# First node pass of a two-layer graph network: another order and other lags in each engine's walk

### Which function is being tuned?

```python
h = relu(layernorm(x))
x = x + gat(h, edge_index, W, att_src, att_dst, bias)     # layer 0: attention over edges and self loops
h = relu(layernorm(x))
x = x + gru_messages(h, edge_index, edge_type_8, ...)      # layer 1: messages by edge type, then a GRU
# in gat, for every node:
h = (x @ W).reshape(N, 4, 32)
a_src = einsum('nhc,hc->nh', h, att_src); a_dst = einsum('nhc,hc->nh', h, att_dst)
# self loops are edges too: a node without another incoming edge gets h itself plus the bias
```

### What was edited?

Nothing is computed otherwise; only the order of the stages in each walk and their lags differ. TensorE issues the transposes of a chunk before the weight product of the chunk ahead of it. ScalarE runs keep_values one beat later and norm_0 one beat earlier, with relu_0 now before norm_0. VectorE's add_x1 moves from lag 18 to 19 and from the head of the beat to the fourth place, the statistics of x from lag 6 to 9, and the quad's small operations change their beats and places. SyncE stores before it loads, and writes the home table from beat 10 on instead of 6.

```diff
-walk(NODE_CHUNKS + 30, (lag(6), 10, set_home), (lag(0), NODE_CHUNKS, load), (lag(26), NODE_CHUNKS, store))
+walk(NODE_CHUNKS + 30, (lag(26), NODE_CHUNKS, store), (lag(0), NODE_CHUNKS, load), (lag(10), 10, set_home))
...
-walk(NODE_CHUNKS + 40, (lag(18), NODE_CHUNKS, add_x1), (per_quad(11), QUADS + LATE, sum_halves),
-     (per_quad(13), QUADS + LATE, first_root), (lag(19), NODE_CHUNKS, stats_1), (per_quad(11), QUADS + LATE, square),
-     (per_quad(13), QUADS + LATE, half_root), (lag(6), NODE_CHUNKS, stats_0), (per_quad(11), QUADS + LATE, variance),
-     (per_quad(13), QUADS + LATE, correction),
-     (per_quad(14), QUADS + LATE, root), (per_quad(15), QUADS + LATE, shift), (per_quad(16 + 4 * LATE), QUADS, keep_norm))
+walk(NODE_CHUNKS + 40, (per_quad(30), QUADS, keep_norm), (lag(9), NODE_CHUNKS, stats_0), (per_quad(14), QUADS + LATE, first_root), (lag(19), NODE_CHUNKS, add_x1),
+     (per_quad(12), QUADS + LATE, sum_halves), (per_quad(14), QUADS + LATE, half_root), (per_quad(13), QUADS + LATE, variance),
+     (per_quad(14), QUADS + LATE, correction), (per_quad(12), QUADS + LATE, square), (per_quad(14), QUADS + LATE, root), (lag(19), NODE_CHUNKS, stats_1),
+     (per_quad(14), QUADS + LATE, shift))
...
-walk(NODE_CHUNKS + 40, (lag(19), NODE_CHUNKS, keep_values), (per_quad(12), QUADS + LATE, deviation),
-     (lag(16), NODE_CHUNKS, norm_0), (lag(17), NODE_CHUNKS, relu_0))
+walk(NODE_CHUNKS + 40, (lag(20), NODE_CHUNKS, keep_values), (lag(17), NODE_CHUNKS, relu_0), (per_quad(13), QUADS + LATE, deviation), (lag(15), NODE_CHUNKS, norm_0))
...
-walk(NODE_CHUNKS + 40, (lag(17), NODE_CHUNKS, w_mm), (lag(16), NODE_CHUNKS, tr_0))
+walk(NODE_CHUNKS + 40, (lag(16), NODE_CHUNKS, tr_0), (lag(17), NODE_CHUNKS, w_mm))
```

### What did one profiled run look like?

The page is one execution under the profiler, slowest core; times in us unless marked ns, Lnnn a source line. Parts: engine busy times, 40 slices in busy tenths (PEclk is TensorE's granted clock), DMA queues, the critical chain, the costliest instruction groups (busy, mean ns, idle before and its releaser), DMA issues. The chain is left out here.

```text
span 2483.8 us, 35326 instructions
## 1 busy us (share of the span) xinstructions
PE 2080.8 (84%) x8381; PEld 1228.0 (49%) x8381; DVE 1878.3 (76%) x5050; ACT 1629.0 (66%) x3505; POOL 1766.2 (71%) x1454
## 2 busy tenths in 40 slices
PE   1678788888847798888888888899599999999995
PEld 0566566666633355454545445555244444444442
DVE  5578877777745688888888888898477777777773
ACT  0588887878857887878787878888344444444441
POOL 2677777776018888888888887633668888888885
PEclk9987886766779998989999989999799999999997
DMA  2677877777665565556565555543523333333320
GB/s 71 190 270 266 268 268 247 260 254 252 242 253 150 155 165 161 160 153 171 155 175 157 166 163 148 163 130 108 153 80 84 92 90 92 92 96 92 89 59 30
DMA packets 302032, 395.59 MB, mean 159 GB/s; under 512 B 38210, under 2 KB 197798, under 8 KB 301826
## 3 DMA queue, kind: packets, MB, share of 16 engines
q1 hardware_dynamic: 257926, 324.38, 40.9%
q0 software_dynamic: 40768, 67.94, 11.4%
q10 hardware_dynamic: 3132, 1.00, 0.2%
HBM read 200.50 MB, written 195.46 MB: 159 GB/s over the span
## 5 line engine op out<-in xcount | busy, mean ns | idle before, releaser
L719 PE MATMUL nP_W<-W_all,nHT 128*128 128x136 f32 x1568 | 316.6, 361 | 106.5 <-ACT nHT L687 95.0
L870 POOL TENSOR_TENSOR gD<-gZ,gD 128x512 f32<-128x512 f32 x196 | 261.8, 1336 | 139.2 <-DVE gD L896 135.7
L719 PEld LDWEIGHTS nP_W<-W_all,nHT 128*128 128x128 f32 x1568 | 266.7, 249 | 184.5 <-ACT nHT L687 183.9
L1311 POOL DMA_INDIRECT out<-mOUT,end_idx x196 | 286.8, 1463 | 84.3 <-issue 57.0
L1433 PE MATMUL mP<-mHM,msgW_sb 128*128 128x512 f32 x784 | 346.2, 594 | 0.0
L1301 POOL DMA_INDIRECT mXS<-half_rows,src_home x196 | 286.6, 1462 | 70.0 <-issue 58.5
L1096 ACT ACTIVATE gHN<-gXR 128x128 f32<-128x128 f32 x784 | 321.1, 484 | 18.7 <-DMA gXR<-half_rows 18.7
L679 ACT ACTIVATE nHN<-nX,nRN 128x128 f32<-128x128 f32 x784 | 321.4, 486 | 0.0
L860 POOL DMA_INDIRECT gVS<-half_rows,src_half x196 | 244.2, 1246 | 38.0 <-issue 37.1
L863 POOL DMA_INDIRECT gDR<-half_rows,dst_idx x196 | 217.7, 1110 | 59.7 <-issue 58.8
L1332 DVE SCALAR_TENSOR_TENSOR mHM<-mTYPE,mHS 128x512 f32<-128x512 int32 x392 | 239.5, 674 | 9.5 <-ACT mHS L1396 9.5
(11 more groups left out here) (226 smaller groups left out, 4365.3 us busy)
## 6 DMA issues: line engine op xcount, KB each, us to landing
half_rows<-nREC SPq DMA_DIRECT2D x196, 544.0 KB
gXR<-half_rows SPq DMA_DIRECT2D x196, 260.0 KB, 4.5
nX<-in_x SPq DMA_DIRECT2D x196, 256.0 KB, 2.9
out<-gOUT SPq DMA_DIRECT2D x196, 256.0 KB, 4.0
half_rows<-gXE SPq DMA_DIRECT2D x49, 272.0 KB
mXD<-half_rows SPq DMA_DIRECT2D x49, 260.0 KB, 4.1
mTYPE<-e_type SPq DMA_DIRECT2D x49, 256.0 KB, 3.1
mKP<-e_keep SPq DMA_DIRECT2D x49, 256.0 KB, 3.5
```

The lines of the kernel that those rows point to most:

```text
L719: i = pe.matmul(P[:, j // 2, j % 2 * WCOLS:(j % 2 + 1) * WCOLS], HT[c % 2][:, j * ROWS:(j + 1) * ROWS], W_all[:, :], start=False, stop=(j ...
L870: pool.tensor_tensor(D[c % 3][:, :], Z[c % 2][:, :], D[c % 3][:, :], ALU.mult).then_inc(zdiff, 1)
L1311: pool.indirect_dma_start(out=out, out_offset=bass.IndirectOffsetOnAxis(ap=end_idx[:, t:t + 1], axis=0), in_=OUT[b][:, j, :], in_offset=No ...
```

### What were the times without the change?

| | before |
|---|---|
| time, median of 3 (lowest to highest) | 2495.47 us (2494.39 to 2495.85) |
| the profiled execution's own time; its span | 2485.55 us; 2483.8 us |
| PE, DVE, ACT, POOL busy, share of span | 84%, 76%, 66%, 71% |
| first node pass, 200 to 600 us: DVE, line 652 waits for the weight product (line 719) | 86.7 us |
| the same: ACT, line 687 waits for the transposes (line 707) | 43.8 us |
| the same: ACT, line 671 waits for the variance (line 618) | 29.7 us |

### What was predicted before the run?

ScalarE was taken to bound the first node pass at full clock, TensorE at the halved clock. Saving 0.11 us a chunk over 196 chunks gives 22 us, less 2 or 3 for filling: 2475 us, between 2452 and 2492.

### Faster or slower?

Change in run time: -4.3%.

| | before | after |
|---|---|---|
| time, median (lowest to highest) | 2494.93 us (2476.68 to 2495.85), 4 runs | 2384.30 us (2382.80 to 2386.89), 4 runs |
| ratio to before, 95% interval | | 0.957 (0.953 to 0.962) |
| the profiled execution's own time; its span | 2485.55 us; 2483.8 us | 2384.01 us; 2382.2 us |
| weight products, first to last | 78.96 to 711.03 us | 68.24 to 573.30 us |
| the same, per chunk (length / 195) | 3.24 us | 2.59 us |

The kernel became 111 us faster, by the medians. The two profiled executions differ by less, since that of the kernel before (2485.55 us) was quicker than its median: the span is 101.6 us shorter. Nearly all of this is in the first node pass, for the next stage begins 100.4 us earlier.

The account below looks back on a forecast made before the run.

Parts of the forecast that it names:

- The quad's hole closes at the full clock: First node pass, 2.4 GHz: ScalarE no longer waits for the quad's variance; about 2.62 us a chunk instead of 2.86.
- The clock: First node pass: a busier TensorE spends more time at the halved clock, 60% instead of 52%; 3.12 us a chunk overall.
- TensorE's new order: First node pass, halved clock: transposes ahead of the weight product close a gap of some 0.15 us, giving 3.57 us a chunk.
- One beat more of filling: First node pass: one more beat to fill the pipeline takes back 2 or 3 us of the 22 us gain.
- The strongest way to the other side: First node pass: halved clock nearly throughout, 3.57 us a chunk, some 65 us slower, about 2560 us; slower had chance 0.10.

### Why was the prediction wrong?

**Main cause.** In the kernel before, VectorE began its beat with add_x1, which adds x to the weight product that TensorE makes one lag earlier, and stood waiting for it: 64.3 us between 200 and 500 us. The quad's small operations came behind it, so the variance reached ScalarE late, ScalarE stood still for 0.9 to 1.1 us once a quad, and TensorE, fed by ScalarE, idled for 1.89 us. The timeline of the kernel before shows that this is a loop, for the late product makes VectorE wait again:

```profile
308.18 0.18 DVE L618 SCALAR_TENSOR_TENSOR nVE<-nSS,nQQ 128x32 f32<-128x32 f32 x1
...
308.39 0.23 ACT L671 ACTIVATE nSD<-nVE 128x32 f32<-128x32 f32 x1 [1.10 <-DVE nVE L618]
...
310.69 1.19 PE L719 MATMUL nP_W<-W_all,nHT 128*128 128x136 f32 x8 [1.89 <-ACT nHT L687]
...
311.92 0.69 DVE L652 TENSOR_TENSOR nREC<-nP_W,nX 128x512 f32<-128x512 f32 x1 [1.23 <-PE nP_W L719]
```

At the full clock VectorE waits 1.4 us a quad in this way (1.23 and 0.17 us). The greater part of the 64.3 us lies in the slow stretches, the runs of chunks whose weight product takes 2.18 us in place of 1.19 us. There TensorE is the limit and VectorE waits 0.8 to 1.4 us in every chunk; that part follows from the clock.

With only add_x1 and ScalarE's keep_values behind it put one lag later in the kernel before, the kernel took 2385.1 us, against 2384.3 us with the whole change and 2490.5 us of the kernel before beside it. So the closer coupling is shown as the cause of the whole gain. With the quad's root one beat later instead, so that only the place of the hole changed, it took 2497.5 us.

**The quad's hole closes at the full clock** was forecast, by VectorE running ahead, with about 2.62 us a chunk. Right: 2.59 us, and the wait for the variance fell from 21.8 to 0.5 us in 300 us. VectorE does not get far ahead, since the variance is done only 0.03 us before ScalarE's root starts. From 11.43 to 10.37 us a quad at the full clock this is 0.27 us a chunk, 52 us over 195 chunks.

**The clock is the step that failed.** The prediction had a busier TensorE spend 60% of its time at 1.2 GHz instead of 52%, which left 0.11 us a chunk of gain. It spent almost none there: two weight products of 196 in the trace took 2.18 us, against 82 of 196 before, and a chunk became 0.65 us shorter. What the closed hole does not account for, 0.38 us a chunk or some 75 us over the pass, is this. The sign was wrong. The kernel before had fallen to 1.2 GHz behind holes, not behind work, as TensorE's timeline of before shows:

```profile
140.83 1.19 PE L719 MATMUL nP_W<-W_all,nHT 128*128 128x136 f32 x8 [0.56 <-ACT nHT L687]
...
144.68 1.23 PE L719 MATMUL nP_W<-W_all,nHT 128*128 128x136 f32 x8 [1.89 <-ACT nHT L687]
145.72 1.05 PE L707 MATMUL nP_T<-ident,nHN 128*128 128x128 f32 x4
146.70 0.63 PE L716 MATMUL nP_W<-bias_parts,ones_bf 3*128 3x272 bf16 x2
147.45 2.18 PE L719 MATMUL nP_W<-W_all,nHT 128*128 128x136 f32 x8
```

After 1.89 us of idleness the same products take 2.18 us. All slow stretches of the kernel before but the one at the start of the pass, 13 of 14, begin right behind such a hole. The changed kernel has one such case, early in the pass; its other slow product is the first of all, at 68.24 us:

```profile
101.20 0.66 PE L705 MATMUL nP_T<-ident,nHN 128*128 128x128 f32 x4 [2.58 <-ACT nHN L678]
...
102.35 2.18 PE L717 MATMUL nP_W<-W_all,nHT 128*128 128x136 f32 x8
```

By the Trainium skill, page "TensorE: Matmul & The Clock Gate", section "A second HAM failure mode: psum-queue depth-cycling", short idle times between groups of matmuls, if frequent enough, made the clock of a bf16 kernel go back and forth between its two levels. The traces agree for the kernel before, with 14 slow stretches. But the changed kernel idles once in every chunk, for 0.35 us as a rule and 0.85 us at most from 105 to 573 us, and its clock stayed up; so it is not the number of idle times alone. The rows of the kernel before could have raised a doubt on the sign: in them the stretch at the full clock is the one with the long holes, and the halved one is busy for 3.88 of 4 us. A timeline from 130 to 150 us would have settled it.

That some 75 us belong to the clock is arithmetic on the two traces: 82 chunks at 3.72 us in place of 2.86 us give 71 us. No run changed the clock and left the holes as they were. With TensorE's order alone changed the mean granted clock from 125 to 700 us rose from 0.75 to 0.88, but ScalarE's wait for the variance grew from 1.0 to 1.5 us a quad, and the kernel took 2483.3 us, ratio 0.9988 (0.9968 to 1.0008).

**TensorE's new order** was counted on to keep TensorE supplied during the ReLU, 0.15 us a chunk at 1.2 GHz. Alone it gave nothing. Without it the rest of the change took 2389.8 us, ratio 0.960 (0.958 to 0.963) against 0.957 (0.953 to 0.962) for the whole, which is no clear difference, and the pass ended 0.4 us later in the trace. At the full clock, ScalarE is the limit and TensorE has time to spare (84 of 100 us busy).

**One beat more of filling** was to cost 2 or 3 us. The reverse happened: the first weight product began at 68.24 us in place of 78.96 us, 10.7 us earlier. Which of the lags gave this was not tried one by one; with TensorE's order left as before it still began at 67.39 us.

**GpSimd's chain** was not in the sum at all, since it had ended 114 us before the barrier. The last weight product moved by 137.7 us (10.7 at the start and 195 times 0.65 us), the next stage by 100.4 us. The remaining 37 us lie under the indirect DMAs, which end at 623 us while the last record store is issued by 593 us. That GpSimd is the new limit of the end of the pass is read from the trace; a shorter chain was not tried. But the kernel before with add_x1 and keep_values a lag later ended its products 12 us after the changed kernel and took the same time, and in both the next stage begins 7.83 us behind the end of GpSimd's chain.

**The strongest way to the other side**, all of the pass at 1.2 GHz because TensorE never rests, rested on the same wrong sign: with TensorE busy for 84 of 100 us the clock stayed at 1.00.

### What carries over to other kernels?

In a software pipeline written as beats and lags, look at the consumer that follows its producer by a single lag and stands at the head of its engine's beat: here it stalled that engine, and whatever came behind it was late for a third engine. Moving the waiting stage that reported the hole only moved the hole; one more lag at the first coupling, which the rings allowed, removed it. When a clock alternates between two levels, look in the timeline at what lies right ahead of each fall before assigning a sign. And before adding up a gain, see which engine ends next: here 37 of 138 us went under GpSimd's chain.

### What did the runs show of the hardware?

- In the kernel before, TensorE's clock fell to 1.2 GHz behind single holes of about 1.9 us; in the changed kernel, with holes of at most 0.85 us, it held 2.4 GHz from 105 to 573 us with TensorE busy for 84% of the time, no less than before (83% from 125 to 700 us). Not every hole did it: of 27 holes of 1.67 to 1.95 us in the kernel before 13 were followed by a fall, and one of 1.89 us ahead of 221.99 us by products of 1.19 us. The changed kernel with add_x1 back at lag 18 had holes of up to 1.62 us between 100 and 570 us and no fall.
- Coming back took a median of 20.8 us in the kernel before, although TensorE was busy for 3.88 of 4 us, 8.2 us with the bias product doubled, and 2.2 us, one product, with the transposes ahead of the product. In the first case 0.12 us without a matmul lay ahead of each product. What decides it was not settled.
- The granted clock of the windows can miss a stretch: from 80 to 120 us of the kernel before it reads 1.00 while every weight product takes 2.18 us. The duration of one known matmul is the better witness.
